# A row's stages in other slots: y's norm, gates, residual, LN2, dB and ffn later, x by tokens earlier

### What is the reference?

```python
xz = x @ W_in;  xh, z = split(xz, 2)                 # x is the LN of the input; 512 channels each
xc = conv3x3_depthwise(xh)                           # SAME padding
dt_r, Bp, Cp = split(xc @ W_xproj)                   # 8, 16, 16
dt_seq = softplus(dt_r @ W_dt + b_dt)
dtN = dt_seq @ W_dtN + b_dtN
def step(h, t):                                      # h: (8, 512, 16)
    dA = exp(dt_t[:, :, None] * A)
    dB = dtN_t * B_t
    h = dA * h + dB[:, None, :] * x_t[:, :, None]
    y = einsum('bdn,bn->bd', h, C_t) + Dskip * x_t
y = (y - mu) / sqrt(var + 1e-5) * ln_g + ln_b
x = x_in + (y * silu(z)) @ W_out + b_out
t = LN(x)                                            # LN2
x = x + ffn(t)                                       # argmax of one-hot fields, shifts, masks,
                                                     # adds 2 * one_hot to columns 64..87
```

### What was edited?

Slots of stages are changed; no instruction is added or taken out. On TensorE xtok (transposing x to tokens) goes from slots 19 to 21 to slots 14 to 16, and yt (transposing y) from 14 to 18 to slots 18 to 21; the first output product goes from 28 to 29. ScalarE's copies follow, one slot behind. On VectorE y's norm goes from 9 and 10 to 11 and 12, the gates from 15, 16, 18, 19 to 18 to 21, the residual from 27, 29, 30 to 30 to 32, LN2's statistics two slots back, dB from 26 to 28, ffn one slot back with its last two additions in slot 0 of the next row. In SyncE's queue the output's store and the states' bounce and load follow.

```diff
 SLOT = {
-    "conv": (0, 1, 3, 4), "xproj": (6,), "dtp": (8, 9, 11, 12), "yt": (14, 15, 16, 18), "xtok": (19, 20, 21),
-    "dttok": (23, 24, 26), "dtn": (27,), "out": (28, 30, 31), "z": (33, 34, 36, 37), "xlnT": (39, 40),
+    "conv": (0, 1, 3, 4), "xproj": (6,), "dtp": (8, 9, 11, 12), "xtok": (14, 15, 16), "yt": (18, 19, 20, 21),
+    "dttok": (23, 24, 26), "dtn": (27,), "out": (29, 30, 31), "z": (33, 34, 36, 37), "xlnT": (39, 40),
     "proj": (42, 43, 45, 46),
 }
...
-                    if s == 2 and exists(i - 2):
+                    if s == 6 and exists(i - 2):
                         store(i - 2)
...
-                    if s == 28 and exists(i + 1):
+                    if s == 30 and exists(i + 1):
                         bounce_states(i + 1)
-                    if s == 32 and exists(i + 1):
+                    if s == 34 and exists(i + 1):
                         load_states(i + 1)
...
                     if s == 6:
                         y_stats(i * KT - 1)
-                    if s == 9:
+                    if s == 11:
                         y_norm(i - 1, 0)
-                    if s == 10:
+                    if s == 12:
                         y_norm(i - 1, 2)
-                    if s in (15, 16, 18, 19):
-                        gate_y(i - 1, (15, 16, 18, 19).index(s))
-                    if s in (27, 29, 30):
-                        add_residual(i - 1, (27, 29, 30).index(s))
-                    if s in (31, 32, 33):
-                        ln2_stats(i - 1, s - 31)
-                    if 39 <= s < 46:
-                        ffn_stage(i - 1, 2 * (s - 39))
-                    if s == 46:
+                    if s in (18, 19, 20, 21):
+                        gate_y(i - 1, s - 18)
+                    if s in (30, 31, 32):
+                        add_residual(i - 1, s - 30)
+                    if s in (33, 34, 35):
+                        ln2_stats(i - 1, s - 33)
+                    if 40 <= s < 47:
+                        ffn_stage(i - 1, 2 * (s - 40))
+                    if s == 47:
                         ffn_mark(i - 1)
-                    if s == 47:
-                        ffn_add_low(i - 1)
+                if exists(i - 2):
+                    if s == 0:
+                        ffn_add_low(i - 2)
...
                 if exists(i + 1):
-                    if s == 26:
+                    if s == 28:
                         make_db(i + 1)
...
-                    if s == 9:
+                    if s == 11:
                         y_norm(i - 1, 1)
-                    if s == 33:
+                    if s == 35:
                         ln2_aggregate(i - 1)
-                    if 39 <= s < 46:
-                        ffn_stage(i - 1, 2 * (s - 39) + 1)
-                    if s == 46:
+                    if 40 <= s < 47:
+                        ffn_stage(i - 1, 2 * (s - 40) + 1)
+                    if s == 47:
                         ffn_weigh(i - 1)
-                    if s == 47:
-                        ffn_add_high(i - 1)
+                if exists(i - 2):
+                    if s == 0:
+                        ffn_add_high(i - 2)
...
+            ffn_add_low(SIDE - 1)
+            ffn_add_high(SIDE - 1)
```

### What does the profiler show before the change?

One profiled execution on the slowest core, in us unless ns is written; L12 is line 12 of the kernel. 1 busy time (PEld: TensorE's weight loads), 2 busy tenths in 40 slices (PEclk: granted clock), 3 DMA queues, 4 the chain that ended last, 5 costly groups with the idle time before them and its releaser, 6 DMA issues.

```text
span 4362.1 us, 101858 instructions
## 1 busy us (share of the span) xinstructions
PE 3367.6 (77%) x33792; PEld 1637.9 (38%) x33792; DVE 3931.4 (90%) x13181; ACT 2803.7 (64%) x5762; POOL 2815.9 (65%) x5195
## 2 busy tenths in 40 slices
PE   5778787878787877777787878787878777777765
PEld 2334333433343334333343334333433343333322
DVE  2899999999999999999999999999999999999998
ACT  2666666666666666666666666666666666666654
POOL 0766666666666666666666666666666666666664
PEclk8778887888778878888888878887888788878776
DMA  3878788878888787878787878788888788787875
GB/s 73 201 184 191 182 187 184 189 184 186 184 192 184 186 187 183 190 180 194 181 193 179 190 183 192 178 188 185 189 186 185 181 188 188 182 189 180 187 165 116
DMA packets 300438, 790.14 MB, mean 181 GB/s; under 512 B 71301, under 2 KB 225926, under 8 KB 226182
## 3 DMA queue, kind: packets, MB, share of 16 engines
q1 hardware_dynamic: 299910, 783.62, 78.0%
HBM read 648.18 MB, written 96.73 MB: 171 GB/s over the span
## 4 chain that ended last, share of the span: by engine, by line
DVE 42%; PE 35%; ACT 11%; issue 6%; DMA 3%; SPq 2%; POOL 1%; ACTq 0%; POOLq 0%; DVEq 0%
PE ps_s L508 7%; DVE h L843 7%; PE ps_y L472 6%; DVE ps_a L827 6%; PE ps_s L563 5%; DVE h L846 5%; DVE ps_a L830 4%; ACT ps_a L618 4%; PE ps_y L456 3%; DMA xb<-xd 3%; DVE yn L915 3%; PE ps_s L517 3%; DVE dt L883 3%; PE ps_s L546 3%; PE ps_s L491 2%
## 5 line engine op out<-in xcount | busy, mean ns | idle before, releaser
L618 ACT ACTIVATE ps_a<-xb,a_n 128x384 f32<-128x384 f32 x2304 | 1247.0, 574 | 988.1 <-DVE h L846 973.5
L1150 POOL TENSOR_TENSOR mp<-ap,h 128x128 f32<-128x128 f32 x2304 | 1120.0, 486 | 544.6 <-ACT ap L628 407.9
L1160 POOL TENSOR_TENSOR h<-mp,up 128x128 f32<-128x128 f32 x2304 | 1090.6, 473 | 475.3 <-PE ps_y L472 293.0
L1140 POOL TENSOR_TENSOR up<-xb,db 128x512 f32<-128x512 f32 x576 | 627.5, 1089 | 486.3 <-DMA xb<-xd 408.5
L846 DVE SCALAR_TENSOR_TENSOR h<-xb,db,ps_a 128x192 f32<-128x192 f32 x2304 | 926.1, 402 | 0.0
L843 DVE SCALAR_TENSOR_TENSOR h<-xb,db,ps_a 128x192 f32<-128x192 f32 x2304 | 920.2, 399 | 2.2 <-PE ps_y L472 0.6
L472 PE MATMUL ps_y<-h,cw 64*32 64x256 f32 x18432 | 806.6, 470 | 93.5 <-DVE h L846 92.7
L827 DVE TENSOR_TENSOR ps_a<-ps_a,h 128x192 f32<-128x192 f32 x2304 | 810.3, 352 | 29.2 <-ACT ps_a L618 26.6
L830 DVE TENSOR_TENSOR ps_a<-ps_a,h 128x192 f32<-128x192 f32 x2304 | 805.6, 350 | 0.0
L628 ACT ACTIVATE ap<-xb,a_n 128x256 f32<-128x256 f32 x1152 | 519.1, 500 | 198.1 <-DMA xb<-xd 196.8
L472 PEld LDWEIGHTS ps_y<-h,cw 64*32 64x32 f32 x18432 | 319.7, 124 | 531.0 <-issue 322.3
(11 more groups left out here) (109 smaller groups left out, 4038.9 us busy)
## 6 DMA issues: line engine op xcount, KB each, us to landing
xb<-xd SPq DMA_DIRECT2D x576, 1024.0 KB, 7.9
xs<-xh SPq DMA_DIRECT2D x196, 192.0 KB, 8.6
xd<-dttok SPq DMA_DIRECT2D x288, 128.0 KB, 6.0
xin<-in_x_dram SPq DMA_DIRECT2D x144, 128.0 KB, 7.0
xd<-xtok SPq DMA_DIRECT2D x192, 96.0 KB
res<-in_x_dram SPq DMA_DIRECT2D x144, 128.0 KB, 7.1
out_dram<-res SPq DMA_DIRECT2D x144, 128.0 KB, 6.8
xd<-xtok SPq DMA_DIRECT2D x192, 64.0 KB
```

Of the source, the lines that this page charges most:

```text
L618: ins = act.activation(ps_a[buf][:, n, 0:2 * VD].rearrange("p (t d) -> p t d", t=2), xb[:, u % XUNITS, 2 * buf:2 * buf + 2, 1, 0:VD], ACT.Exp,
L1140: pool.tensor_tensor(up[:, Q % 2], x4, db4.broadcast_to([P, 4, 2, VP]), ALU.mult).then_inc(u_ready, 1)
L1150: pool.tensor_tensor(mp[:, G % 2], ap[:, Q % 2, G % 4], h[:, (G - 1) % HRING, :, VD:HALF], ALU.mult) \
L1160: pool.tensor_tensor(h[:, G % HRING, :, VD:HALF], mp[:, G % 2], up[:, Q % 2, G % 4], ALU.add) \
```

### How long did it take before?

| | before |
|---|---|
| median of 3 runs | 4375.35 us (4368.41 to 4375.43) |
| profiled execution, its own time | 4363.87 us |
| its span | 4362.1 us |
| VectorE (DVE) busy | 3931.4 us, 90% |
| TensorE (PE) busy | 3367.6 us, 77% |
| GpSimd (POOL) busy | 2815.9 us, 65% |
| ScalarE (ACT) busy | 2803.7 us, 64% |
| mean busy share of the 16 DMA engines, queue 1 | 78.0% |
| granted TensorE clock, mean | 0.812 |

### What happened to the run time?

The edit saved 4.7% of the run time.

| | before | after |
|---|---|---|
| median | 4375.39 us (4 runs) | 4167.72 us (4158.76 to 4174.82, 4 runs) |
| ratio | | 0.9528, 95% interval 0.9509 to 0.9548 |
| profiled execution, its own time / span | 4363.87 / 4362.1 us | 4169.49 / 4167.7 us |
| VectorE busy / idle | 3931.4 / 430.7 us | 3925.3 / 242.4 us |
| ScalarE waited for xb before GpSimd's decay (L628) | 196.8 us | 394.2 us |

VectorE's work is the same to 6 us; what went is idle time.

What follows compares the result with a forecast made beforehand. VectorE was taken to bound the kernel, busy 3931 of 4362 us. Nearly all of four waits' 307.9 us would go and 50 come back: 4375 - 308 + 50 = 4117 us; predicted 4115, 8 times in 10 between 4060 and 4220.

Steps and rivals of the forecast that it cites:

- Two slots later that scale is there: VectorE at y's norm: it waited 1.86 us in a row for ScalarE's scale; two slots later no wait, 113.2 us in all.
- dB and the residual needed their own two slots: VectorE: both move back two slots, 2.4 us or more, against mean waits of 1.15 and 1.21 us (55.0 and 92.8 in all).
- I let 50 us come back: Estimate of other waits growing, possibly at the gates and the state inputs: 50 us added back to the time.
- The gates: VectorE's gates lose a slot of distance to yn; ScalarE's queue, up to two slots ahead, was expected to cover it.
- The late inputs: ScalarE already waits 196.8 us for xb; shorter rows leave the 1 MB loads less time, DMA engines 78% busy.
- The strongest way to the other side: Four gates each wait some 1.86 us behind ScalarE's full queue: 357 us, time about 4424 us; chance of slower 0.04.

### Why was the prediction right, and by how much its terms were off?

The main cause of the measured gain is the one forecast. VectorE, 90% busy, had 307.9 us of its idle time at four places where it asked for a value a slot or two too early: the scale of y's norm, the output product, dt's product for dB, LN2's scale. After the change these read 17.7 us. That is 290.2 us less idle with the same work, 103.1 us of idle time came back elsewhere, and the median fell by 207.7 us to 4167.7, inside the stated 4060 to 4220. Made by halves, the change bears it out: with the output product and all that follows it moved alone the kernel took 4311.3 us (0.9868 of the kernel before), with y's norm, the gates and x by tokens moved alone 4224.4 us (0.9673), and together these make up the whole.

The granted TensorE clock rose too, from 0.812 to 0.836 in the profiled executions. It doesn't order the times: the kernel with the later stages alone moved had 0.831 at 4310 us, the one with the earlier stages alone moved 0.815 at 4224 us. What the clock itself gave was not parted from the rest.

"Two slots later that scale is there" held: y's norm waited 113.2 us before and 0.6 after. One slot was enough for LN2's scale: 46.9 to 0.6.

That dB and the residual needed their own two slots was only half right. With norm, gates and x by tokens moved and the later stages left in their old slots, dB's wait fell from 55.0 to 6.8 us and the residual's from 92.8 to 53.7, and that half alone gave 3.3% of the time, the later stages alone 1.3%. Their products were late in part because ScalarE copied y out late: TensorE's wait for that copy was 151.9 us before and 93.2 with those stages alone moved. It was late behind decays that waited for VectorE, which had the gates to do just then, and not mainly behind the copy of x by tokens: with all else as changed and x by tokens back ahead of y's copy TensorE waited 72.8 us. Which of the moved stages gave how much of this, no run shows.

The step that was off is the term "I let 50 us come back". 103.1 us came back. The forecast sum was 4117 us, and the result 4168: 53 us by this term and 17.7 us by what stayed of the four waits, less 6.1 us of busy time and 13 us by which the profiled executions differ less than the medians.

- The gates: the prediction held that ScalarE's queue could run far enough ahead to cover the lost slot. For three of the four it did; the first gate of a row, in slot 18, took 45.0 of the gates' 47.4 us. The reason isn't a busy ScalarE: in the row looked at its queue stood 2.2 us at GpSimd's decay, whose inputs hadn't landed, and yn (the scaled copy of y that the gate reads) now comes behind that decay. With y turned ahead of x by tokens, so that yn comes before it, the gates' wait was 2.2 us; with loads of half the size it was 2.2 us too.
- The late inputs: named as a risk, and rightly; ScalarE's wait for them doubled from 196.8 to 394.2 us. VectorE felt them through ScalarE's order, at the first gate and at slot 32. The prediction put this down to shorter rows and busy DMA engines. At the first gate the times fit it: the load was issued in time, 3.3 us behind a group of other loads (7.0 before), and took 11.3 us to land (7.6 before). At slot 32 it is SyncE's queue: twelve stores of x by tokens take 8.7 us to issue, and the load for steps 32 to 35 stands behind them. It did so before the change as well, 4.1 us late, but VectorE's waits for dB and the residual then came ahead of slot 32, and it showed no wait there. With the later stages alone moved VectorE waited 115.8 us there; with six of the same twelve stores put behind that load the decay's wait was gone and the time went from 4311 to 4255 us (ratios 0.987 and 0.973).
- Not foreseen: at slot 32 TensorE's sum of states is nearly as late: after the change VectorE waited 15.3 us there for its decay and 22.1 us behind this sum. The third output product waits for the bank that the first residual addition empties, and the sum waits for the product. With dB and the first residual addition a slot earlier and the stores split, slot 32's waits fell from 37.5 to 2.4 us, yet the kernel was 20 us slower than the whole change on the same chip, since the moved stores made the next load late and sz (silu(z), which the gates use later) waited 60.3 us at slot 35. The loads of that stretch share one queue with 18 stores, twelve of x by tokens and six of dt.
- Also not foreseen: 19.4 us at slot 10. It is VectorE's wait for a decay from ScalarE; in the row looked at ScalarE stood 1.7 us at a product of TensorE's for dt, with the decay of steps 10 and 11 behind it.

The strongest way to the other side, that all four gates wait 1.86 us each, happened at one gate in a smaller form: 45.0 us over 46 rows, some 1 us a row.

The reorder that gives room to x by tokens is itself worth little: with it undone and all else as changed the kernel took 4183 us, 15 us more, and the whole change itself took 4187 us when it was measured again.

Open: what moving the dt product or the decay would do to slot 10 wasn't tried, nor a fourth buffer for the inputs.

### What carries over to other kernels?

Where a nearly full engine works through a fixed order of stages, list its waits by the slot they fall in: a wait of up to two steps in every row, as here, is a stage asked for too early or made too late, and moving the user a slot or two back is worth up to that wait. Here a third of it (103.1 of 290.2 us) came back at the next tightest places; expect some of it to, and look for them in the other engines' queues: a value is late not only when its engine is busy but when something ahead of it in the same queue waits for a DMA. DMAs that are issued one by one hold back the load behind them for their issue time (8.7 us for twelve here), and each way of placing them that was tried made some load late.

### What did the runs show of the hardware?

Issuing cost: after the whole change twelve DMAs of 32, 64 and 96 KB (768 KB in all) took SyncE's queue 8.5 us and six of 128 KB (768 KB too) 4.3 us, about 0.71 us each, while a 1 MB load took 0.55 us to issue. So in these rows it was the number of DMAs, and not their bytes, that filled the queue.

Less idle time was partly eaten by longer operations: with the same 13181 instructions VectorE's busy time was 3910.6 us with only y's norm, the gates and x by tokens moved, and 3967.3 us with loads of half the size. The product of 128x48 by the ffn's amplitude had a median of 196 ns after the change and up to 1097 ns with loads of half the size, ending with a 1.06 us operation of GpSimd; its line grew from 21.9 to 61.5 us, most of the 42 us that VectorE's busy time rose. The step operations that read PSUM stayed at 401 to 402 ns in both of these. The Trainium skill, page "SBUF — State Buffer", section "SBUF: two separate sides", says that VectorE and GpSimd share a port pair as an exclusive lock that one holds for its whole instruction, and that a VectorE operation with two SBUF inputs can be blocked by a GpSimd operation that reads SBUF. The trace agrees where it was looked at: the pair of VectorE operations took 1.35 us and ended at 2041.35, beside a GpSimd operation from 2040.22 to 2041.28. So a small SBUF operation can hide a wait as busy time, and idle time alone doesn't count what a move is worth.

A ratio is not the same each time a kernel is measured: the whole change gave 0.9528 (0.9509 to 0.9548) and, when measured again, 0.9581 (0.9565 to 0.9597) of the kernel before, so the two intervals don't meet. Whether another chip makes the difference isn't shown.
